# Order of the feed-forward weight slabs: mean and ternary of W1, then mean and ternary of W2

## The diff under test

Means are admitted in two blocks of 32, the second when all 32 ternary slabs of W1 are planned. Behind each block one threshold job for its matrix goes into the stream, with one column of the sums and of the thresholds. The rule for the casts of Wo is as it was, and so are the pacing, the buffers and the arithmetic of each slab.

```diff
--- before.py
+++ after.py
@@ -372,11 +372,11 @@
             while state["slab"] >= 1.0:
                 if g > 0 and slabs["woc"] < NWO and slabs["gamma"] >= 24 + 4 * slabs["woc"]:
                     slab(steps, "woc")
-                elif slabs["gamma"] < 64:
+                elif slabs["gamma"] < min(64, 32 * (1 + slabs["quant"] // 32)):
                     slab(steps, "gamma")
-                    if slabs["gamma"] == 64:
-                        stream.insert(1, ("gam",))
-                elif slabs["quant"] < 64 and ("gam",) in fjobs:
+                    if slabs["gamma"] % 32 == 0:
+                        stream.insert(1, ("gam", slabs["gamma"] // 32 - 1))
+                elif slabs["quant"] < 64 and ("gam", slabs["quant"] // 32) in fjobs:
                     if slabs["quant"] >= 32 and state["keys"]:
                         break
                     slab(steps, "quant")
@@ -981,8 +981,10 @@
                             m.then_inc(t_f, 1)
                         continue
                     if job[0] == "gam":
-                        e.wait_ge(v_gacc, 1)
-                        e.matmul(bank[:, 0:2], s_ones_sq[:], s_gacc[:], start=True, stop=True).then_inc(t_f, 1)
+                        w = job[1]
+                        e.wait_ge(v_gacc, w + 1)
+                        e.matmul(bank[:, 0:1], s_ones_sq[:], s_gacc[:, w:w + 1], start=True, stop=True
+                                 ).then_inc(t_f, 1)
                         continue
                     for k in range(k0, k1):
                         if job[0] == "wo":
@@ -1151,10 +1153,10 @@
                     ln1a(s[1])
                 elif s[0] == "gamma":
                     gamma(s)
-                    if s[1] == 63:
-                        e.wait_ge(v_gam, 64)
-                        e.reduce_sum(s_gacc[:], s_gcol[:].rearrange("p (w k) -> p w k", w=2), AX.X
-                                     ).then_inc(v_gacc, 1)
+                    if s[1] % 32 == 31:
+                        w = s[1] // 32
+                        e.wait_ge(v_gam, 32 * w + 32)
+                        e.reduce_sum(s_gacc[:, w:w + 1], s_gcol[:, 32 * w:32 * w + 32], AX.X).then_inc(v_gacc, 1)
                 elif s[0] == "over_k":
                     e.wait_ge(t_f, last_k + 1)
                 elif s[0] == "over":
@@ -1181,11 +1183,12 @@
                         proj_out(job, bank, v_f)
                     elif job[0] == "gam":
 
-                        e.tensor_scalar(s_th[:], bank[:, 0:2], 0.5 / (D * FF), 0.5 * EPS, ALU.mult, ALU.add
+                        w = job[1]
+                        e.tensor_scalar(s_th[:, w:w + 1], bank[:, 0:1], 0.5 / (D * FF), 0.5 * EPS, ALU.mult, ALU.add
                                         ).then_inc(v_f, 1)
                         e.wait_ge(v_f, fev[i][1] + 1)
-                        e.tensor_scalar(s_nth[:], s_th[:], -1.0, None, ALU.mult).then_inc(v_th, 1)
-                        e.wait_ge(v_th, 1)
+                        e.tensor_scalar(s_nth[:, w:w + 1], s_th[:, w:w + 1], -1.0, None, ALU.mult).then_inc(v_th, 1)
+                        e.wait_ge(v_th, w + 1)
                     elif job[0] == "wo":
                         _, t, half = job
                         if t == 0 and half == 0:
```

## The program it belongs to

```python
# x: (8, 4096, 1024), 16 heads of 64, d_ff = 4096, all float32
def _quantize(W):
    gamma = mean(abs(W))                       # one number for the whole matrix
    return clip(round(W / (gamma + 1e-5)), -1, 1)

x = x + layernorm(causal_attention(layernorm(x)))
h = relu(layernorm(x) @ quantize(W1).T + b1)   # W1: (4096, 1024)
x = x + layernorm(h @ quantize(W2).T + b2)     # W2: (1024, 4096)
```

## Baseline

| what | us |
|---|---|
| time, median of 3 runs (lowest to highest) | 2077.87 (2077.07 to 2080.05) |
| the profiled execution's own time | 2078.53 |
| span of its slowest core (fastest core) | 2077.0 (2066.5) |
| TensorE busy / VectorE busy / ScalarE busy in the span | 1965.0 / 955.3 / 1359.3 |
| means (start of first and last) | 94.7 to 458.9 |
| casts of Wo | 237.3 to 410.1 |
| ternary W1 | 469.7 to 607.2 |
| ternary W2 | 610.8 to 724.1 |
| first matmul with Wo / first with ternary W2 | 550.5 / 740.5 |
| 270 to 460: TensorE busy, VectorE busy of 190 | 178.47, 111.24 |
| 580 to 640: TensorE busy, VectorE busy of 60 | 50.41, 53.32 |

### Its profile

How to read it: one execution, slowest core, us unless ns; L and a number is a source line. 1 busy time by engine, 2 the same in 40 slices (tenths; PEclk the granted TensorE clock), 3 DMA queues, 4 the chain that set the end, 5 groups by cost and what they waited for, 6 DMA issues and landing times.

```text
span 2077.0 us, 47545 instructions; the slowest of 8 cores (2066.5 to 2077.0 us)
## 1 busy us (share of the span) xinstructions
PE 1965.0 (95%) x16781; PEld 1009.8 (49%) x17014; DVE 955.3 (46%) x1612; ACT 1359.3 (65%) x1642; POOL 164.2 (8%) x297
## 2 busy tenths in 40 slices
PE   5998899989789999999999999999999999999998
PEld 2434455445344555555555555555555554444443
DVE  5455665647588844334433353235223530624403
ACT  3555787878677788777877787777877864122130
POOL 3110011111111100000000010000000000100000
PEclk9999999999899999999999999999999999999999
DMA  9899999897798555224632363236422630513301
GB/s 293 246 254 257 267 258 262 241 244 232 213 280 249 177 136 162 91 60 123 168 93 57 98 182 106 58 89 164 118 66 62 166 102 11 152 51 80 104 1 71
DMA packets 251811, 313.74 MB, mean 151 GB/s; under 512 B 140608, under 2 KB 173376, under 8 KB 251584
## 3 DMA queue, kind: packets, MB, share of 16 engines
q1 hardware_dynamic: 209904, 159.92, 30.9%
q0 software_dynamic: 41680, 150.76, 22.9%
HBM read 220.95 MB, written 67.37 MB: 139 GB/s over the span
## 4 chain that ended last, share of the span: by engine, by line
PE 83%; issue 6%; ACT 4%; DVE 4%; DMA 3%; SPq 0%; POOL 0%; ACTq 0%; DVEq 0%; POOLq 0%
PE pF L1005 17%; PE pF L995 16%; PE pS L934 13%; PE pO L954 11%; PE pS L995 5%; PE pF L873 5%; PE pS L1005 5%; PE pF L990 4%; ACT s_PT L1336 3%; PE pF L867 3%; PE pS L873 2%; PE pS L867 1%; PE pS L990 1%; DMA s_bv<-bv 1%; DMA s_oT<-O 1%
## 5 line engine op out<-in xcount | busy, mean ns | idle before, releaser
L1336 ACT ACTIVATE s_PT<-pS,s_cneg 128x1024 bf16<-128x1024 f32 (+3 forms) x1152 | 1138.0, 1039 | 307.2 <-PE pS L934 304.1
L954 PEld LDWEIGHTS pO<-s_kv,s_PT 128*128 128x128 bf16 x8448 | 336.8, 97 | 146.0 <-issue 14.3
L1005 PE MATMUL pF<-s_w2q,s_hT 128*128 128x512 fp8e4 x1600 | 380.5, 380 | 0.8 <-DVE s_z L1196 0.7
L934 PE MATMUL pS<-s_q,s_kv 64*128 64x512 bf16 (+3 forms) x2304 | 350.6, 365 | 22.8 <-ACT s_PT L1336 15.0
L954 PE MATMUL pO<-s_kv,s_PT 128*128 128x65 bf16 x8448 | 353.5, 193 | 8.2 <-DVE s_PT L1136 4.6
L995 PE MATMUL pF<-s_ln3T,s_w1q 128*128 128x512 bf16 x1429 | 344.5, 380 | 13.1 <-issue 10.4
L1005 PEld LDWEIGHTS pF<-s_w2q,s_hT 128*128 128x128 bf16 x1600 | 142.1, 98 | 196.8 <-issue 50.0
L1203 DVE TENSOR_SCALAR s_hT<-pF,s_b1T 128x512 bf16<-128x512 f32 x160 | 120.0, 750 | 255.2 <-PE pF L995 251.2
L995 PEld LDWEIGHTS pF<-s_ln3T,s_w1q 128*128 128x128 fp8e4 x1520 | 133.4, 98 | 190.8 <-issue 56.1
L1270 ACT ACTIVATE s_rstd<-s_st,s_eps 128x1 f32<-128x1 f32 x128 | 37.6, 293 | 234.7 <-DVE s_st L1028 234.4
L934 PEld LDWEIGHTS pS<-s_q,s_kv 64*128 64x128 bf16 x2304 | 111.2, 93 | 96.9 <-issue 51.2
(11 more groups left out here) (108 smaller groups left out, 1401.3 us busy)
## 6 DMA issues: line engine op xcount, KB each, us to landing
s_kv<-KV SPq DMA_DIRECT2D x288, 260.0 KB, 3.5
s_gbuf<-w POOLq DMA_DIRECT2D x128, 512.0 KB, 6.0
s_xb<-x SPq DMA_DIRECT2D x32, 512.0 KB, 8.2
s_xr<-x POOLq DMA_DIRECT2D x32, 512.0 KB, 5.8
X<-s_z POOLq DMA_DIRECT2D x32, 512.0 KB, 4.0
s_tb<-X POOLq DMA_DIRECT2D x32, 512.0 KB, 5.7
y<-s_y POOLq DMA_DIRECT2D x30, 512.0 KB, 2.9
KV<-s_stV SPq DMA_DIRECT2D x16, 528.0 KB, 6.6
```

The costliest lines, as they stand in the source:

```text
L934: m = e.matmul(pS[n % 2][:, par * 512 + lo:(par + 1) * 512], kv[ro, (c % 4) * 128:(c % 4 + 1) * 128], s_q[q % 3][ro, lo:512], start=True, ...
L954: m = e.matmul(pO[par][:, t * 128:t * 128 + 65], s_PT[n % 4][:, par * 512 + t * 128:par * 512 + (t + 1) * 128], kv[:, vo:vo + 65], start=( ...
L1005: m = e.matmul(bank, s_hT[:, k * 512 + (t % 4) * 128:k * 512 + (t % 4 + 1) * 128], s_w2q[:, k * 1024 + half * 512:k * 1024 + (half + 1) * ...
L1336: e.activation(hv(s_PT[n % 4][:])[:, :, lo:512], hv(pS[n % 2][:])[:, :, lo:512], AF.Exp, bias=s_cneg[:, pr:pr + 1], scale=0.125).then_inc( ...
```

## Timing with the edit

Change in run time: +1.1%.

| | before | changed |
|---|---|---|
| time, median (lowest to highest without disturbed executions) | 2078.96 (2077.07 to 2080.05) | 2103.23 (2096.22 to 2104.82) |
| ratio to before, 95% interval | | 1.0109 [1.0073, 1.0144] |
| span of the fastest and the slowest core, profiled execution | 2066.5, 2077.0 | 2059.0, 2100.1 |

The kernel is 1.1% slower, outside the range of the prediction.

A forecast was written before the change was run, and what follows sets the result against it. The prediction took TensorE, busy for 95% of the span, to bound the kernel; -4 us from relieved VectorE and +2 us for the second threshold job gave about -2 us, so 2076 us, range 2066 to 2086.

The forecast's parts named there:

- within 0.2%: Whole kernel: the changed time stays within 0.2% of before; chance 0.5.
- TensorE bounds the kernel: Whole kernel: TensorE is busy for 95% of the span, and the change acts before that.
- Moving 26 us of VectorE work away from 460 to 607 us: Slab stretch beside attention and projections: about 26 us of VectorE work moves earlier; at most some 4 us come back.
- The second threshold job costs 0 to 2 us: Added threshold job: VectorE stood 3.2 us for the first, mostly hidden from TensorE, so 0 to 2 us.
- The eighth Wo cast lands near 537 us: Slab 92, just ahead of the first output projection, which waits until 550.5 us for its transposed operand anyway, 10.9 us.
- W2's ternary slabs keep their end near 725 us: End of the slab stream: still behind the same 104 slabs, finished near 725 us, first used at 740.5 us.
- Little of it is on the path: In 440 to 740 us TensorE waited for VectorE's key and query evictions only 2.3 and 1.7 us.
- strongest way to the other side: Eighth cast or W2 slabs come late, TensorE stands and restarts at a lower clock, like the 10.9 us stall: about 2089 us.

## Review

### Why the prediction was wrong

It forecast 2076 us (2066 to 2086) with "within 0.2%" as the likeliest; measured were 2103.23 us, 1.1% more than before. Point by point:

- **TensorE bounds the kernel, and the end is set by when the feed-forward products begin: right.** From the first ff1 matmul to the end a core needs 1437 to 1442 us, changed or not.
- **Moving 26 us of VectorE work away from 460 to 607 us gives back some 4 us: right in direction, too small.** Cores without a backlog span 2059.0 to 2062.7 us against 2066.5 to 2077.0 before. With the loads of the W2 means halved, so that the backlog is rare, the median core took 2063.1 us against 2069.8: about 7 us, of which the fewer bytes may have given a part. The prediction had counted only TensorE's direct waits for evictions; where the rest came from was not taken apart.
- **The second threshold job costs 0 to 2 us: its direct wait was larger.** TensorE stood 2.6 to 3.3 us for its small sum near 600 us on each of the eight cores; before, it had no such wait. What of this reaches the end is not resolved. With the job split and the old order of slabs kept the ratio is 1.0006 [0.9971, 1.0042], an interval wider than 2 us.
- **The eighth Wo cast lands near 537 us, ahead of the first output projection, whose 10.9 us wait stays: right enough.** The cast came at 528.2 us on the slowest core, 9 us earlier than worked out, the wait was 10.6 us. Admitting the casts at their old places left the kernel slower than before (1.0068 [1.0040, 1.0095]).
- **W2's ternary slabs keep their end near 725 us: they moved with the core.** They ended some 16 us ahead of that on the cores without backlog (709.1 us on one of them), and 24 us behind it on the slowest (748.2), always before their first use (725.3 and 764.4).
- **The failed step: "Little of it is on the path", so relieving VectorE could only give, "at most some 4 us".** The sum had no term for what a faster VectorE sets free. Every slab that VectorE finishes frees the buffer for a next 512 KB load (from 440 to 740 us before, GpSimd, which issues the loads, stood 114.4 us in 31 waits for VectorE's ternary slabs of W1), and in 540 to 620 us the DMA engines were already 0.91 to 0.94 busy in the trace of before. With 1.21 us a slab in place of 2.03, the loads ran faster there where nothing backed up (17 or 18 slab loads in 80 us on three cores of the changed kernel, 15 or 16 on those of before), and 19 of 32 cores took over 2080 us.

  On the slowest core slab loads landed after 13.7 us (7.3 on the fastest core, 6.0 before), the issue of a transposing DMA took 8 us instead of 1.4, and the first ff1 product waited 19.8 us for its transposed operand, 20.9 us on another core. That wait is 19.8 of the 32.4 us which the slowest core took longer than the fastest between its first Wo and its first ff1 matmul; another core took 14 us longer without it, 7.3 of them in waits for keys and values. Behind the 19.8 us wait TensorE ran at the lower of its two clock levels (1.2 instead of 2.4 GHz) for about 5 us: the granted clock was 0.53 in 660 to 665 us, and 1.00 in the next 5. It had been low before that wait too, behind shorter ones, 0.84 on average in 600 to 640 us against 1.00 on the cores without backlog. The kernel is as slow as its slowest core.

The main cause is VectorE's shorter work per slab between 460 and 607 us, by which loads start sooner and the transfers around them back up. That the shorter work alone makes the loss is shown. The kernel before with its W1 slabs cut to one VectorE operation of 1.28 us, and nothing of the change in it, took 1.0079 [1.0050, 1.0108] of before, with the same wait for the same operand (11.8 us) and 18 of 28 cores over 2080 us. The way back is shown in the main. The changed kernel with 0.8 us of unused VectorE work added to each mean of W2 had the typical core of before (2070.4 against 2069.8 us) and 4 of 28 cores over 2080 us, yet two executions of 2092.03 and 2089.02 us, still some 0.5% over before; with 1.2 us added it took 0.9984 [0.9946, 1.0021] of before, with 13 of 72 cores over 2080 us against 31 of 140, on a chip on which the changed kernel was not run. That the bytes matter is shown by halving those of the loads of the W2 means, with VectorE left fast: 7 of 64 cores over 2080 us instead of 19 of 32, and 1.0013 [0.9981, 1.0046] of before.

The prediction's strongest way to the other side was that a cast of Wo or the W2 slabs come late, and that TensorE stands and restarts at a lower clock, 2089 us. A stall of that kind came, but from other triggers: neither the cast nor the W2 slabs were late, and its size was that of one stall and no slower transfers around it.

The Trainium skill, "DMA: Bandwidth & Descriptors", section "Issuing engines are not separate DMA queues", states that DMAs started by different engines run on the same 16 DMA engines and interleave. The traces fit it: the slab loads are issued by GpSimd and the transposes by SyncE, and fewer bytes in the first made the second quick again. With half loads the median issue of the four transposes ahead of ff1 was 1.2 to 1.5 us on seven of eight cores; on the five backed-up cores of the changed kernel it was 3.3 to 8.3 us.

Left open: why one core backs up and another with the same program does not, in one execution and not in the next; and whether it takes the closer mean pace or a single collision of slab loads with a transpose, since each run changed both. A high DMA share alone does not do it: in 270 to 460 us before, the share was 0.94 at 249 GB/s, and TensorE waited for no transfer. The Trainium skill, "HBM Reference", section "Specifications (TRN2)", says that two cores share the bandwidth of one memory domain; no run here had a core without its neighbour, so a part of that in the backlog was not tried. A lead, found afterwards and not tested: in the three kernels that lost time (the changed one, the one with short W1 slabs, the one with early casts) 73 of 116 cores were over 2080 us, and of the 58 pairs with neighbouring numbers (0 and 1, 2 and 3, and so on) 37 had one core over 2080 us and the other not, where independent cores would give some 27.

### What to carry to other kernels

An engine off the critical path can be the brake that keeps transfers apart. Where a stretch keeps the DMA engines nearly always busy (0.91 to 0.94 here) and a transfer in it will soon be waited for, price a shorter consumer not only by the waits it ends but by the loads that it starts sooner, and look at which transfer there is waited for in the end. On eight cores judge by the spans of all cores: here the three cores without backlog in the profiled execution span 10 to 14 us less than the median core of before, while the time lost 24.

### What was unexpected of the hardware

- The same program ran in two ways on its eight cores within one execution: 2059.0 us on one core and 2100.1 on another, and 32 of the 41 us lie between the first Wo and the first ff1 matmul. In the slow way the DMA engines moved less in 580 to 600 us (176 to 234 GB/s on the five slow cores, 275 to 292 on the three others), while being about as busy or busier (1.02 to 1.38 against 1.13 or 1.14).
- Issuing a transposing DMA for ff1 took SyncE 1.2 to 2.6 us on the cores without backlog and up to 13.9 us on cores with it. Everything behind it in SyncE's order, the key and value loads too, then starts late (4.9 us of waits for `s_kv`). Before the change a long one was there too, just ahead of the first Wo product: the first two transposes of the attention output took 11.4 us together, one of them 9.6, and TensorE waited 10.9 us.
- The kernel before has cores over 2080 us now and then: 8 of 120 on one chip, 31 of 140 on another, whose undisturbed median was 2090.9 us against 2078.9. No trace shows whether these backed up. The 0.6% between the chips is over half of the effect; each ratio above is to before on its own chip.
